# New orders for the three engines of a decoder layer's batch loop, and a gate product one column wider

## The chip, the cores and the metric

One core of a Trainium2 chip runs the whole program. The metric is device time in microseconds (us) of one execution; lower is better. TensorE (PE) multiplies matrices into PSUM, ScalarE (ACT) computes exponentials and copies, VectorE (DVE) reduces and scales, GpSimd (POOL) does small work and some DMAs, and SyncE (SP) issues the other DMAs. Each engine runs its own instructions strictly in the order written, and they wait for each other through semaphores.

## What is computed

Eight sequences of 512 tokens with 256 features pass one decoder layer, all in float32:

```python
x = layernorm(x + self_attention(x))             # 16 query heads of 16, 4 key/value heads
x = layernorm(x + cross_attention(x, ctx))       # 16 heads of 64, causal
x = layernorm(x + ffn(x))

def ffn(x):                                       # x: 4096 x 256
    gu = x @ shared_gate_up_w                     # 256 x 1024
    shared = silu(gu[:, :512]) * gu[:, 512:] @ shared_down_w
    shared = shared * sigmoid(x @ shared_gate_w)  # one column
    logits = x @ gate_w                           # 64 experts
    w, idx = top_k(softmax(logits), 8)            # weights normalized over the 8
    # each expert takes at most 128 tokens, in order of arrival:
    # silu(t @ up[:, :128]) * t @ up[:, 128:] @ down, weighted and summed back
```

## The kernel before, in words

The program has three parts. A first stage does the self-attention of sequence 0. A loop of seven iterations does, in iteration b, the cross-attention and the shared part of the feed-forward of sequence b, and beside them the self-attention of sequence b+1. A last stage does the cross-attention and feed-forward of sequence 7; behind it the 64 experts run over tokens gathered by indirect DMA, and a last layernorm. The first and the last stage have their orders from functions that the change leaves alone.

Inside the loop the order of the work is written out by hand in three tables, `LOOP_TENSOR`, `LOOP_SCALAR` and `LOOP_VECTOR` (lines 125 to 159). A word is a piece of work with its number; the same word in another table is another engine's share of that piece. POOL walks `LOOP_TENSOR` too, but acts only on `k1`, `ln1`, `ln2`, `keys` and `down:1`. The words:

- `Q2:u`, `K2:u`: projections of cross-attention for unit u (two heads), on PE four matmuls; ACT copies with the bias (L1080, L1086), DVE makes the low part (L1168). `V2:n`: half a row tile of values.
- `S2:n`, n = 4u + row tile: scores, 8 matmuls of 128 to 512 columns. DVE takes the row maximum (`S2`, L1173), ACT the exponential (`S2`, L1054), DVE divides by the sum (`R2:n`, L1182). `T2:n`: PE transposes the probabilities into the PSUM tile `T`, of which there is one, so `T2:n` waits until `T2:n-1` was copied out to `pT`: by DVE where n is a multiple of 4, by ACT else (L493). `PV2:u`: values times probabilities, 16 matmuls; ACT evacuates it (L1044).
- `M:g,i`: self-attention scores for the maxima of group g (two matmuls of 48 rows); DVE reduces them (L1293, two instructions). `NT:g`: PE transposes the maxima of a group, ACT casts them to `negrow` (L1092), SP sends them by DMA into the queries. `X:g,i`: scores again, now transposed and with the maxima subtracted; ACT takes the exponential (L1097, two instructions). `PV1:g,k`: values times probabilities, 8 matmuls. `E1`, `SM`, `RS`: copy, sum and division of a group.
- `o2h:n`, `o2:n`: output projection of cross-attention, 16 matmuls each. `ln1`, `norm1`, `ln2`, `norm2`: layernorm on DVE and POOL. `x1T`, `x2T`: transposes of its result.
- `gate:0`: the 64 logits and the shared gate's column, for four row tiles (L946). ACT and then DVE turn it into routing weights (a chain of some ten small DVE instructions, L1237 to L1256). `ug`, `uu`: shared up projections; ACT takes the tanh (L1126), DVE multiplies (L1337, L1343). `down`: the shared down projection. `keys`, `pick`: bookkeeping of which token goes to which expert.

PSUM sets the other waits. All of `M`, `X` and `S2` share the two slots of `S`: a piece takes the slot that the last but one before it used, in the order of `LOOP_TENSOR`, and waits until that was read. The projections and small pieces take turns in the two halves of `G` in the same way.

Of the kernel before, what the change touches and what calls it, by code (L numbers as in the profile page):

```python
# [1482 lines left out]
```

## Time and profile before

| | us |
|---|---|
| median of 3 runs | 2270.59 (2266.5 to 2271.27) |
| the profiled execution's own time | 2264.24 |
| its span, first to last instruction | 2262.5 |
| the seven loop iterations, 137.0 to 1821.9 | 1684.9 |
| one iteration (the third) | 239.7 |
| mean granted TensorE clock over the span | 0.932 |

The profiled execution is 0.3% below the median. A row of the timeline merges equal instructions that follow each other: start, length, engine, line, what is written and read, how many, and in brackets the idle time of the engine before it and what ended that. Rows of windows give, for a stretch, its length, then the busy time (and count) of PE, PE's weight loads, DVE, ACT and POOL, the granted clock, and the DMAs' share and rate.

### The profile page before, as it was taken

What the parts mean: (1) busy time and instruction counts of PE and PEld (TensorE: products, weight loads), DVE (VectorE), ACT (ScalarE), POOL (GpSimd) and SP (SyncE); (2) the same over time, 40 slices, a digit from 0 to 9 for tenths busy, and PEclk for the clock granted to TensorE, in tenths of its full rate; (3) what the DMA queues carried; (4) which work ended last, traced back from release to release, by engine and by line L of the source; (5) the groups of instructions that cost most, each with busy time, mean ns of one, the idle gap of its engine ahead of it and who ended that gap; (6) DMA issues with size and microseconds to landing.
All of it is one profiled execution on the core that took longest, in us unless ns stands there. A gap on an engine that the chain in (4) does not pass through costs nothing.

```text
span 2262.5 us, 33619 instructions
## 1 busy us (share of the span) xinstructions
PE 1945.5 (86%) x10259; PEld 1109.1 (49%) x10259; DVE 1331.9 (59%) x3235; ACT 985.4 (44%) x2361; POOL 272.8 (12%) x257
## 2 busy tenths in 40 slices
PE   5999999989999999989899999899999989755550
PEld 2355545554555455554555455545555455434440
DVE  4457664766476646755576647664766467354334
ACT  1546344644465254625463446444562546212223
POOL 2010001000000001000100010000000000028885
PEclk8799999998999899989999999989998989879995
DMA  7202000200012000200020002000120000049987
GB/s 215 82 29 52 15 13 30 52 24 13 20 34 52 12 11 30 55 18 16 28 54 15 13 30 52 24 13 20 33 54 12 11 1 1 12 136 224 214 194 244
DMA packets 78267, 122.02 MB, mean 54 GB/s; under 512 B 12448, under 2 KB 50592, under 8 KB 77440
## 3 DMA queue, kind: packets, MB, share of 16 engines
q1 hardware_dynamic: 62256, 86.78, 13.6%
q0 software_dynamic: 15824, 32.94, 6.6%
q8 instruction: 93, 1.52, 0.3%
q14 instruction: 94, 0.77, 0.1%
HBM read 82.30 MB, written 37.13 MB: 53 GB/s over the span
## 4 chain that ended last, share of the span: by engine, by line
PE 70%; DMA 9%; DVE 7%; ACT 6%; issue 5%; POOL 2%; SPq 0%; DVEq 0%; ACTq 0%; POOLq 0%
PE G L788 33%; DMA sum<-xT,idx_add 7%; PE G L938 7%; PE T L930 7%; PE S L920 6%; PE T L853 5%; PE S L829 4%; PE S L843 4%; ACT pT L493 2%; DVE negmax L1293 2%; PE G L867 1%; PE G L861 1%; PE S L915 1%; ACT probs L1054 1%; ACT zT L1044 1%
## 5 line engine op out<-in xcount | busy, mean ns | idle before, releaser
L1293 DVE TENSOR_REDUCE negmax<-S 128x1 f32<-128x512 f32 x512 | 325.1, 684 | 150.3 <-PE S L829 143.2
L1097 ACT ACTIVATE pT<-S 128x512 f32<-128x512 f32 x512 | 274.1, 600 | 235.9 <-PE S L843 233.4
L1054 ACT ACTIVATE probs<-S,negmax 128x128 f32<-128x128 f32 (+3 forms) x512 | 266.2, 529 | 81.9 <-DVE negmax L1173 80.9
L1173 DVE TENSOR_REDUCE negmax<-S 128x2 f32<-128x256 f32 (+3 forms) x256 | 209.2, 820 | 65.3 <-PE S L920 65.3
L930 PE MATMUL T<-ident,probs 128*128 128x128 f32 x1280 | 192.4, 282 | 56.7 <-ACT pT L493 39.4
L493 ACT COPY pT<-T 128x512 f32<-128x512 f32 (+2 forms) x192 | 153.8, 801 | 166.4 <-PE T L930 165.3
L930 PEld LDWEIGHTS T<-ident,probs 128*128 128x128 f32 x1280 | 142.4, 142 | 138.0 <-issue 76.5
L920 PE MATMUL S<-k2s,parts 64*128 64x128 f32 (+3 forms) x1536 | 188.6, 351 | 0.0
L788 PE MATMUL G<-wo,zT 128*128 128x256 f32 x768 | 175.0, 385 | 10.9 <-DVE zT L1303 6.0
L1182 DVE TENSOR_SCALAR probs<-probs,rrow 128x128 f32<-128x128 f32 (+3 forms) x512 | 174.8, 384 | 9.1
L938 PE MATMUL G<-pT,v2s 128*64 128x512 f32 (+3 forms) x1024 | 161.3, 459 | 4.9 <-ACT pT L493 4.9
L788 PEld LDWEIGHTS G<-wo,zT 128*128 128x128 f32 x768 | 144.5, 191 | 38.4 <-issue 19.7
L678 POOL TENSOR_SCALAR varps<-mv 128x4 f32<-128x4 f32 x16 | 3.7, 229 | 1256.1 <-DVE mv L1195 1256.1
L788 PE MATMUL G<-x1T,wq 128*128 128x512 f32 x256 | 138.6, 674 | 6.5 <-ACT x1T L1042 6.5
L853 PE MATMUL T<-pT,v1s 128*32 128x512 f32 x1024 | 142.2, 644 | 0.0
L788 PE MATMUL G<-xT,supw 128*128 128x512 f32 x256 | 135.0, 661 | 3.8 <-DVEq L1340 3.3
L920 PEld LDWEIGHTS S<-k2s,parts 64*128 64x128 f32 x1536 | 115.0, 186 | 28.7 <-issue 0.6
L788 PE MATMUL G<-wv,cT 128*128 128x512 f32 x256 | 125.5, 618 | 1.1 <-DVEq L1322 1.1
L788 PE MATMUL G<-cT,wk 128*128 128x512 f32 x256 | 121.9, 603 | 0.0
L938 PEld LDWEIGHTS G<-pT,v2s 128*64 128x64 f32 x1024 | 70.6, 142 | 96.6 <-issue 80.5
L1054 ACT ACTIVATION_READ_ACCUMULATOR probs<-S,negmax 128x1 f32 x512 | 104.9, 205 | 0.0
L743 POOL DMA_INDIRECT sum<-xT,idx_add x64 | 101.9, 1592 | 23.5 <-issue 19.9
(164 smaller groups left out, 2609.3 us busy)
## 6 DMA issues: line engine op xcount, KB each, us to landing
zT<-fn_expert_gate_up_w_dram SPq DMA_DIRECT2D x64, 256.0 KB, 3.3
q_parts<-q1parts SPq DMA_DIRECT2D x32, 256.0 KB, 2.3
pT<-L_ffn_expert_down_w_dram SPq DMA_DIRECT2D x64, 128.0 KB, 3.7
k1st<-k_parts SPq DMA_DIRECT2D x48, 128.0 KB, 4.1
q1st<-q_parts SPq DMA_DIRECT2D x96, 64.0 KB, 4.5
parts<-q_parts SPq DMA_DIRECT2D x96, 64.0 KB, 2.2
token_table<-x2s POOLq DMA_DIRECT2D x8, 640.0 KB, 3.7
xT<-in_x_turned_dram SPq DMA_DIRECT2D x8, 512.0 KB, 4.1
```

The source lines that it names most:

```text
L493: copy(pT[:, u % 2, :, 0:nk, qt * P:(qt + 1) * P], T[:, :, 0:nk * P].rearrange("p j (k n) -> p j k n", k=nk)).then_inc(pt_ready, 1)
L743: pool.indirect_dma_start(out=sums[s % YS], out_offset=bass.IndirectOffsetOnAxis(ap=idx_add[:, s:s + 1], axis=0), in_=yo[:, s % PU, :], in ...
L788: last = nc.tensor.matmul(dst, a, m, start=(i == 0), stop=(i == n - 1))
L853: i = nc.tensor.matmul(T[32 * h:32 * h + 32, g % 2, :], v1s[:, kt, g, :], p1[:, kt, h, :], start=(kt == 0), stop=(kt == NT - 1), skip_grou ...
L920: i = nc.tensor.matmul(banks[j][:, 0:w], parts[rows, u % 2, qpart, qt * P:(qt + 1) * P], k2s[rows, u % 2, kpart, 0:w], start=False, stop=( ...
L930: i = nc.tensor.transpose(T[:, j, kt * P:(kt + 1) * P], probs[:, n % 3, j, kt * P:(kt + 1) * P], ident[:])
L938: i = nc.tensor.matmul(dst[64 * j:64 * j + 64, kt * P:SEQ], v2s[:, kt, h * HD2:(h + 1) * HD2], pT[:, n % 2, j, kt, kt * P:SEQ], start=(kt ...
L1054: nc.scalar.activation(probs[:, n % 3, j, 0:w], s_slot(at, "S2", n)[:, j, 0:w], ACT.Exp, bias=negmax[:, n % 4, j:j + 1], accum_out=rowsum[ ...
L1097: nc.scalar.activation(p1[:, i // 2, 2 * (i % 2) + j, :], s_slot(at, "X", n)[:, j, :], ACT.Exp).then_inc(s_sem(at, "X", n, j), 1)
L1173: nc.vector.tensor_reduce(negmax[:, n % 4, :], s_slot(at, "S2", n)[:, :, 0:w], AX_X, ALU.max, negate=True).then_inc(nm_ready, 1)
L1182: i = nc.vector.tensor_scalar(probs[:, n % 3, j, 0:w], probs[:, n % 3, j, 0:w], rrow[:, n % 4, j:j + 1], None, ALU.mult)
L1293: nc.vector.tensor_reduce(negmax1[:, g % 2, j, i % 2, i // 2:i // 2 + 1], s_slot(at, "M", n)[:, j, :], AX_X, ALU.max, negate=True).then_in ...
```

## The change

The three loop tables get new orders of the same words (216, 139 and 169 of them, each once as before). `gw`, the gate's weights, grows from 65 to 66 columns, the last of them zeros written by POOL at the start, and the gate's results lie 66 columns apart in PSUM. The number of matmuls stays the same.

```diff
--- before.py
+++ after.py
@@ -27,6 +27,7 @@
 FU = FS // P
 FI = 128
 ROW = D + E
+GW = E + 2
 NROW = TOK + CAP
 EPS = 1e-5
 MASKED = -1e30
@@ -123,39 +124,39 @@
 
 
 LOOP_TENSOR = """
-    x1T:0 x1T:1 Q2:0 Q2:1 S2:0 S2:1 S2:2 S2:3 T2:0 K2:2 T2:1 S2:4 Q2:2 T2:2 T2:3 S2:5 S2:6 PV2:0 T2:4 S2:7 q1:0 T2:5
-    S2:8 K2:3 T2:6 Q2:3 S2:9 T2:7 S2:10 T2:8 PV2:1 S2:11 q1:1 T2:9 S2:12 K2:4 T2:10 S2:13 T2:11 Q2:4 S2:14 PV2:2
-    T2:12 S2:15 k1:0 S2:16 T2:13 K2:5 S2:17 T2:14 Q2:5 T2:15 S2:18 PV2:3 T2:16 S2:19 v1:0 S2:20 T2:17 K2:6 T2:18
-    S2:21 Q2:6 T2:19 S2:22 S2:23 T2:20 PV2:4 K2:7 S2:24 T2:21 S2:25 T2:22 T2:23 Q2:7 S2:26 PV2:5 T2:24 S2:27 T2:25
-    S2:28 T2:26 S2:29 S2:30 T2:27 S2:31 T2:28 PV2:6 M:0,0 T2:29 T2:30 T2:31 M:0,1 M:0,2 PV2:7 M:0,3 o2h:0 M:0,4
-    M:0,5 o2:0 o2h:1 M:0,6 M:0,7 o2:1 NT:0 ln2:0 M:1,0 M:1,1 V2:0 V2:1 X:0,0 M:1,2 x2T:0 M:1,3 V2:2 M:1,4 x2T:1
-    M:1,5 X:0,1 M:1,6 X:0,2 gate:0 M:1,7 X:0,3 X:0,4 M:2,0 M:2,1 PV1:0,0 ug:0 uu:0 NT:1 PV1:0,1 X:0,5 X:0,6 M:2,2
-    ug:1 M:2,3 X:0,7 uu:1 keys:0 M:2,4 X:1,0 PV1:0,2 M:2,5 X:1,1 ug:2 M:2,6 V2:3 X:1,2 PV1:0,3 M:2,7 X:1,3 PV1:1,0
-    SM:0 X:1,4 M:3,0 uu:2 NT:2 X:1,5 M:3,1 PV1:1,1 X:1,6 M:3,2 ug:3 X:1,7 M:3,3 uu:3 X:2,0 PV1:1,2 M:3,4 RS:0 X:2,1
-    M:3,5 PV1:1,3 M:3,6 X:2,2 V2:4 M:3,7 X:2,3 down:0 X:2,4 PV1:2,0 SM:1 X:2,5 V2:5 NT:3 PV1:2,1 PV1:2,2 X:2,6 X:2,7
-    down:1 X:3,0 X:3,1 PV1:2,3 RS:1 X:3,2 V2:6 X:3,3 X:3,4 SM:2 PV1:3,0 X:3,5 X:3,6 RS:2 X:3,7 PV1:3,1 PV1:3,2
-    PV1:3,3 SM:3 V2:7 RS:3 o1:0 o1:1 K2:0 K2:1 ln1:0
+    x1T:0 x1T:1 Q2:0 Q2:1 S2:0 S2:1 S2:2 S2:3 T2:0 K2:2 T2:1 Q2:2 S2:4 T2:2 T2:3 S2:5 S2:6 PV2:0 T2:4 S2:7 T2:5 q1:0
+    S2:8 K2:3 T2:6 Q2:3 S2:9 T2:7 S2:10 T2:8 PV2:1 S2:11 T2:9 q1:1 S2:12 K2:4 T2:10 S2:13 T2:11 Q2:4 S2:14 T2:12
+    S2:15 PV2:2 k1:0 T2:13 S2:16 K2:5 T2:14 Q2:5 S2:17 T2:15 S2:18 PV2:3 T2:16 S2:19 S2:20 v1:0 T2:17 K2:6 T2:18
+    S2:21 Q2:6 T2:19 S2:22 S2:23 T2:20 PV2:4 K2:7 T2:21 S2:24 S2:25 T2:22 T2:23 Q2:7 S2:26 PV2:5 T2:24 S2:27 T2:25
+    S2:28 T2:26 S2:29 S2:30 T2:27 S2:31 T2:28 M:0,0 T2:29 T2:30 PV2:6 T2:31 M:0,1 M:0,2 PV2:7 M:0,3 M:0,4 o2h:0 o2:0
+    M:0,5 M:0,6 o2h:1 M:0,7 o2:1 NT:0 M:1,0 M:1,1 V2:0 V2:1 X:0,0 ln2:0 M:1,2 x2T:0 M:1,3 V2:2 M:1,4 x2T:1 X:0,1
+    M:1,5 X:0,2 M:1,6 gate:0 M:1,7 X:0,3 NT:1 PV1:0,0 ug:0 X:0,4 M:2,0 PV1:0,1 uu:0 M:2,1 X:0,5 M:2,2 X:0,6 ug:1
+    X:0,7 M:2,3 uu:1 keys:0 M:2,4 X:1,0 PV1:0,2 X:1,1 M:2,5 ug:2 M:2,6 X:1,2 PV1:0,3 V2:3 M:2,7 X:1,3 SM:0 PV1:1,0
+    X:1,4 M:3,0 uu:2 X:1,5 M:3,1 PV1:1,1 X:1,6 NT:2 M:3,2 ug:3 X:1,7 M:3,3 uu:3 X:2,0 PV1:1,2 M:3,4 M:3,5 RS:0 X:2,1
+    PV1:1,3 X:2,2 M:3,6 V2:4 M:3,7 X:2,3 down:0 SM:1 X:2,4 X:2,5 PV1:2,0 PV1:2,1 NT:3 V2:5 PV1:2,2 X:2,6 X:2,7
+    down:1 X:3,0 X:3,1 PV1:2,3 X:3,2 RS:1 V2:6 X:3,3 X:3,4 SM:2 PV1:3,0 X:3,5 X:3,6 RS:2 X:3,7 PV1:3,1 PV1:3,2
+    PV1:3,3 SM:3 V2:7 RS:3 o1:0 o1:1 K2:0 ln1:0 K2:1
 """
 LOOP_SCALAR = """
-    x1T:0 x1T:1 Q2:0 Q2:1 S2:0 S2:1 S2:2 K2:2 T2:1 S2:3 T2:2 S2:4 T2:3 Q2:2 S2:5 S2:6 PV2:0 T2:5 q1:0 S2:7 K2:3 T2:6
-    S2:8 T2:7 Q2:3 S2:9 S2:10 PV2:1 S2:11 T2:9 q1:1 T2:10 K2:4 S2:12 T2:11 Q2:4 S2:13 S2:14 PV2:2 k1:0 S2:15 T2:13
-    T2:14 K2:5 S2:16 T2:15 S2:17 Q2:5 S2:18 PV2:3 T2:17 S2:19 K2:6 T2:18 S2:20 S2:21 T2:19 Q2:6 S2:22 S2:23 T2:21
-    PV2:4 K2:7 T2:22 S2:24 T2:23 Q2:7 S2:25 PV2:5 S2:26 T2:25 S2:27 S2:28 T2:26 S2:29 T2:27 S2:30 T2:29 S2:31 PV2:6
-    T2:30 T2:31 PV2:7 NT:0 V2:0 X:0,0 x2T:0 V2:2 X:0,1 x2T:1 X:0,2 X:0,3 gate:0 X:0,4 ug:0 X:0,5 X:0,6 NT:1 ug:1
-    X:0,7 X:1,0 keys:0 ug:2 X:1,1 X:1,2 E1:0 X:1,3 X:1,4 X:1,5 NT:2 X:1,6 ug:3 X:1,7 X:2,0 X:2,1 E1:1 X:2,2 X:2,3
-    V2:4 X:2,4 X:2,5 NT:3 V2:5 X:2,6 X:2,7 X:3,0 X:3,1 E1:2 X:3,2 V2:6 X:3,3 X:3,4 X:3,5 X:3,6 X:3,7 E1:3 V2:7 K2:0
+    x1T:0 x1T:1 Q2:0 Q2:1 S2:0 S2:1 S2:2 K2:2 T2:1 S2:3 Q2:2 T2:2 S2:4 T2:3 S2:5 S2:6 T2:5 PV2:0 q1:0 S2:7 T2:6 K2:3
+    S2:8 Q2:3 T2:7 S2:9 PV2:1 S2:10 S2:11 T2:9 q1:1 K2:4 T2:10 S2:12 T2:11 S2:13 Q2:4 S2:14 PV2:2 S2:15 k1:0 T2:13
+    K2:5 T2:14 S2:16 Q2:5 T2:15 S2:17 S2:18 PV2:3 T2:17 S2:19 K2:6 S2:20 T2:18 S2:21 T2:19 Q2:6 S2:22 PV2:4 S2:23
+    T2:21 K2:7 T2:22 S2:24 T2:23 S2:25 Q2:7 S2:26 T2:25 S2:27 S2:28 T2:26 PV2:5 S2:29 T2:27 S2:30 T2:29 S2:31 T2:30
+    T2:31 PV2:6 PV2:7 NT:0 V2:0 X:0,0 x2T:0 V2:2 x2T:1 X:0,1 X:0,2 X:0,3 gate:0 ug:0 X:0,4 NT:1 X:0,5 X:0,6 ug:1
+    X:0,7 X:1,0 X:1,1 keys:0 ug:2 E1:0 X:1,2 X:1,3 X:1,4 X:1,5 NT:2 X:1,6 ug:3 X:1,7 X:2,0 X:2,1 E1:1 X:2,2 V2:4
+    X:2,3 X:2,4 X:2,5 V2:5 NT:3 X:2,6 X:2,7 X:3,0 X:3,1 E1:2 X:3,2 V2:6 X:3,3 X:3,4 X:3,5 X:3,6 X:3,7 E1:3 V2:7 K2:0
     K2:1
 """
 LOOP_VECTOR = """
-    pick:4 Q2:0 S2:0 S2:1 Q2:1 R2:0 R2:1 S2:2 T2:0 S2:3 R2:2 pick:5 R2:3 S2:4 pick:6 K2:2 S2:5 R2:4 S2:6 Q2:2 T2:4
-    R2:5 S2:7 R2:6 q1:0 S2:8 pick:7 R2:7 R2:8 S2:9 K2:3 pick:8 Q2:3 R2:9 S2:10 T2:8 S2:11 R2:10 S2:12 pick:9 R2:11
-    q1:1 S2:13 pick:10 K2:4 R2:12 Q2:4 S2:14 T2:12 R2:13 S2:15 R2:14 pick:11 k1:0 pick:12 R2:15 S2:16 S2:17 K2:5
-    R2:16 S2:18 R2:17 Q2:5 pick:13 T2:16 S2:19 S2:20 R2:18 v1:0 R2:19 K2:6 S2:21 R2:20 pick:14 S2:22 T2:20 Q2:6
-    S2:23 R2:21 R2:22 pick:15 S2:24 R2:23 S2:25 R2:24 K2:7 S2:26 R2:25 Q2:7 T2:24 S2:27 R2:26 S2:28 R2:27 S2:29
-    S2:30 R2:28 R2:29 R2:30 T2:28 S2:31 R2:31 M:0,0 M:0,1 M:0,2 M:0,3 M:0,4 o2:0 M:0,5 M:0,6 M:0,7 o2:1 M:1,0 ln2:0
+    pick:4 Q2:0 S2:0 S2:1 Q2:1 R2:0 S2:2 R2:1 T2:0 S2:3 R2:2 pick:5 S2:4 R2:3 K2:2 S2:5 R2:4 S2:6 R2:5 Q2:2 T2:4
+    pick:6 S2:7 S2:8 R2:6 q1:0 R2:7 pick:7 R2:8 S2:9 K2:3 T2:8 S2:10 R2:9 Q2:3 S2:11 pick:8 R2:10 pick:9 R2:11 S2:12
+    q1:1 R2:12 S2:13 K2:4 pick:10 R2:13 S2:14 Q2:4 T2:12 S2:15 pick:11 R2:14 k1:0 pick:12 S2:16 R2:15 R2:16 K2:5
+    S2:17 Q2:5 S2:18 pick:13 R2:17 S2:19 S2:20 T2:16 v1:0 R2:18 pick:14 R2:19 K2:6 S2:21 R2:20 S2:22 Q2:6 T2:20
+    S2:23 R2:21 pick:15 R2:22 S2:24 S2:25 R2:23 K2:7 R2:24 S2:26 R2:25 Q2:7 T2:24 S2:27 R2:26 S2:28 R2:27 S2:29
+    S2:30 R2:28 R2:29 T2:28 S2:31 R2:30 M:0,0 R2:31 M:0,1 M:0,2 M:0,3 M:0,4 o2:0 M:0,5 M:0,6 M:0,7 o2:1 M:1,0 ln2:0
     M:1,1 norm2:0 V2:1 M:1,2 M:1,3 M:1,4 M:1,5 M:1,6 M:1,7 gate:0 ug:0 M:2,0 M:2,1 uu:0 M:2,2 ug:1 M:2,3 M:2,4 uu:1
-    M:2,5 ug:2 M:2,6 V2:3 M:2,7 SM:0 M:3,0 uu:2 M:3,1 M:3,2 ug:3 M:3,3 uu:3 M:3,4 M:3,5 M:3,6 RS:0 M:3,7 pick:0
-    down:0 SM:1 pick:1 down:1 RS:1 SM:2 RS:2 SM:3 pick:2 RS:3 o1:0 o1:1 ln1:0 K2:0 norm1:0 K2:1 pick:3
+    M:2,5 M:2,6 ug:2 V2:3 M:2,7 SM:0 M:3,0 uu:2 M:3,1 M:3,2 ug:3 M:3,3 uu:3 M:3,4 M:3,5 M:3,6 RS:0 M:3,7 pick:0
+    down:0 SM:1 pick:1 down:1 RS:1 SM:2 RS:2 SM:3 RS:3 pick:2 o1:0 o1:1 ln1:0 K2:0 norm1:0 K2:1 pick:3
 """
 
 
@@ -241,7 +242,7 @@
         wk2 = sb("wk2", [P, DC, H * HD2])
         wv2 = sb("wv2", [P, DC, H * HD2])
         wo2 = sb("wo2", [P, UNITS, D])
-        gw = sb("gw", [P, DC, E + 1])
+        gw = sb("gw", [P, DC, GW])
         supw = sb("supw", [P, DC, 2 * FS])
         sdownw = sb("sdownw", [P, FU, D])
         bq1c = sb("bq1c", [P, DC])
@@ -475,7 +476,7 @@
 
             return [T, G][s % PU // 2][:, s % 2, :]
 
-        CONSTS = 13
+        CONSTS = 14
         W_CROSS = 11
         ROUND_STEPS = 2 * CAP // 8
 
@@ -650,6 +651,7 @@
             nc.gpsimd.memset(found[:], 0.0).then_inc(consts, 1)
             nc.gpsimd.memset(turned[:], 0.0).then_inc(consts, 1)
             pool.wait_ge(consts, 7)
+            nc.gpsimd.memset(gw[:, :, E + 1:GW], 0.0).then_inc(consts, 1)
             nc.gpsimd.affine_select(out=sum_rows[:], in_=sum_rows[:], compare_op=ALU.not_equal, fill=1.0, base=-HD1,
                                     pattern=[[-32, 4]], channel_multiplier=1).then_inc(consts, 1)
 
@@ -946,7 +948,7 @@
                     pe.wait_ge(w_ffn, 16 * 4)
                     dst = bank(at, "gate", 0, ("x2T", 0), ("x2T", 1))
                     for t in range(NT):
-                        i = product(dst[:, t * (E + 1):(t + 1) * (E + 1)], [xT[:, c, t * P:(t + 1) * P] for c in range(DC)],
+                        i = product(dst[:, t * GW:(t + 1) * GW], [xT[:, c, t * P:(t + 1) * P] for c in range(DC)],
                                     [gw[:, c, :] for c in range(DC)])
                     i.then_inc(g_ready, 1)
                 elif kind == "keys":
@@ -1107,10 +1109,10 @@
                 elif kind == "gate":
                     a.wait_ge(gmax_done, at.batch + 1)
                     for t in range(NT):
-                        nc.scalar.activation(gexp[:, t, :], g_bank(at, "gate", 0)[:, t * (E + 1):t * (E + 1) + E], ACT.Exp,
+                        nc.scalar.activation(gexp[:, t, :], g_bank(at, "gate", 0)[:, t * GW:t * GW + E], ACT.Exp,
                                              bias=gneg[:, t:t + 1], accum_out=gsum[:, t:t + 1])
 
-                    nc.scalar.activation(gtmp[:, :, 0], g_bank(at, "gate", 0)[:, 0:NT * (E + 1)].rearrange("p (t e) -> p t e", t=NT)[:, :, E],
+                    nc.scalar.activation(gtmp[:, :, 0], g_bank(at, "gate", 0)[:, 0:NT * GW].rearrange("p (t e) -> p t e", t=NT)[:, :, E],
                                          ACT.Tanh, scale=0.5).then_inc(g_sem(at, "gate", 0), 1)
                 elif kind == "keys":
                     g_written(a, at, "keys", 0)
@@ -1217,7 +1219,7 @@
 
             def gate(at):
                 g_written(v, at, "gate", 0)
-                logits = g_bank(at, "gate", 0)[:, 0:NT * (E + 1)].rearrange("p (t e) -> p t e", t=NT)[:, :, 0:E]
+                logits = g_bank(at, "gate", 0)[:, 0:NT * GW].rearrange("p (t e) -> p t e", t=NT)[:, :, 0:E]
                 nc.vector.tensor_reduce(gneg[:], logits, AX_X, ALU.max, negate=True).then_inc(gmax_done, 1)
                 g_landed(v, at, "gate", 0)
                 v.wait_ge(keyv_done, 1 + at.batch)
```

## Rows read from the trace of the kernel before

**Rows 1.** The page: TensorE over the whole span.
```profile
PE 1945.5 (86%) x10259; PEld 1109.1 (49%) x10259; DVE 1331.9 (59%) x3235; ACT 985.4 (44%) x2361; POOL 272.8 (12%) x257
```

**Rows 2.** Windows: all seven loop iterations as one stretch.
```profile
137.00:1821.90 1684.90, 1578.25 (x8310) 881.12 (x8309) 1062.21 (x2457) 809.28 (x1928) 62.35 (x57) 0.96 0.11 28
```

**Rows 3.** Windows: four stretches of the third iteration, clock fourth from the end.
```profile
626.10:718.72 92.62, 87.83 (x569) 52.84 (x569) 72.73 (x182) 61.32 (x164) 1.21 (x1) 1.00 0.16 38
718.72:731.37 12.65, 10.11 (x59) 5.20 (x59) 7.23 (x15) 5.21 (x12) 0.00 (x0) 0.87 0.23 64
...
761.08:780.00 18.92, 17.37 (x58) 8.61 (x57) 10.31 (x35) 6.38 (x20) 0.83 (x1) 0.65 0.10 35
780.00:858.52 78.52, 75.12 (x373) 38.48 (x373) 38.30 (x76) 35.03 (x69) 2.09 (x4) 1.00 0.03 9
```

**Rows 4.** Timeline of PE, third iteration, around the end of cross-attention.
```profile
714.02 0.88 PE L930 MATMUL T<-ident,probs 128*128 128x128 f32 x6 [0.96 <-DVE probs L1182]
...
718.72 0.41 PE L930 MATMUL T<-ident,probs 128*128 128x128 f32 x2 [0.17 <-ACT pT L493]
719.06 2.38 PE L938 MATMUL G<-pT,v2s 128*64 128x512 f32 x16
...
723.22 0.84 PE L930 MATMUL T<-ident,probs 128*128 128x128 f32 x6 [0.77 <-ACT pT L493]
725.84 1.36 PE L930 MATMUL T<-ident,probs 128*128 128x128 f32 x8 [1.77 <-ACT pT L493]
...
728.30 3.14 PE L938 MATMUL G<-pT,v2s 128*64 128x512 f32 x16
```

**Rows 5.** Timeline of DVE in the same stretch.
```profile
720.61 0.42 DVE L493 COPY pT<-T 128x256 f32<-128x256 f32 x1
720.94 1.22 DVE L1173 TENSOR_REDUCE negmax<-S 128x2 f32<-128x1024 f32 x1
```

**Rows 6.** Timeline of ACT in the same stretch.
```profile
719.50 0.21 ACT L1054 ACTIVATION_READ_ACCUMULATOR probs<-S,negmax 128x1 f32 x1
722.49 0.59 ACT L493 COPY pT<-T 128x512 f32<-128x512 f32 x1 [2.78 <-PE T L930]
```

**Rows 7.** Timeline of PE, third iteration, around the gate.
```profile
758.52 1.01 PE L843 MATMUL S<-q1st,k1st 49*128 49x512 f32 x2
...
761.08 3.67 PE L788 MATMUL G<-gw,xT 128*128 128x65 f32 x16
...
769.07 1.28 PE L829 MATMUL S<-k1st,parts 48*128 48x512 f32 x2 [0.99 <-ACT pT L1097]
...
772.14 4.74 PE L788 MATMUL G<-xT,supw 128*128 128x512 f32 x8
```

**Rows 8.** Timeline of DVE around the gate.
```profile
765.52 1.29 DVE L1293 TENSOR_REDUCE negmax<-S 128x1 f32<-128x512 f32 x2 [4.06 <-PE S L829]
...
774.27 0.17 DVE L1256 TENSOR_SCALAR token_key<-token_key 128x4 f32<-128x4 f32 x1
```

**Rows 9.** Timeline of ACT: the last instruction of the gate.
```profile
768.34 0.19 ACT L1113 ACTIVATE gtmp<-G 128x4 f32<-128x4 f32 x1
```

**Rows 10.** Groups of instructions by line and form: gate and `v1`.
```profile
L788 PE MATMUL G<-gw,xT 128*128 128x65 f32 x128 | 27.9, 405 | 0.8 <-ACT xT L1042 0.8
...
L788 PE MATMUL G<-wv,xT 128*128 128x64 f32 x128 | 16.0, 278 | 0.0
```

**Rows 11.** Windows of PE's gate matmuls alone, second iteration: length, busy, clock.
```profile
521.10:521.66 0.56, 0.54 (x5) 1.00 0.00 0
521.67:524.30 2.63, 2.63 (x13) 0.50 0.02 6
```

**Rows 12.** Windows of `v1`'s matmuls alone, third iteration.
```profile
685.16:687.17 2.01, 2.00 (x16) 1.00 1.11 220
```

**Rows 13.** ACT's cast of `NT:0`, and PE's `X:0,0` behind it.
```profile
748.25 0.26 ACT L1092 CAST negrow<-G 16x128 fp32r<-16x128 f32 x1 [16.07 <-PE G L836]
...
752.64 0.50 PE L843 MATMUL S<-q1st,k1st 49*128 49x512 f32 x2
```

## The prediction, made before the change was run

> **What bounds the kernel.** I read the page first. TensorE is busy for 86% of the span and no other engine for more than 59% [rows 1]. Then the windows of the loop: seven iterations take 1684.9 us, or 240.7 us each, and TensorE is busy for 1578.3 us of them [rows 2]. So the loop is TensorE's queue. What an order can win is its idle time, (1684.9 - 1578.3) / 7 = 15.2 us an iteration, and some of what the low clock costs: the mean grant is 0.96 of full.
>
> Third, windows of the parts of one iteration [rows 3], to see where this lies. The steady part of cross-attention (92.62 us) has 4.8 us of idle at full clock. The last steps of cross-attention, from `T2:28` to the end of `PV2:7`, take 12.65 us and TensorE is idle in 2.5 of them, at clock 0.87. From the gate to `ug:1`, 18.92 us hold 1.55 us of idle and the clock is 0.65: 35% of the stretch is missing clock, the worst place of the loop. The remaining 78.52 us have 3.4 us of idle. The moves that matter are those in the second and the fourth of these stretches. The other six iterations repeat this pattern.
>
> **The 66th column.** The group rows tempt: the gate's matmuls of 65 columns take 405 ns, `v1`'s of 64 columns 278 ns [rows 10], as if the odd width were slow. The windows say otherwise. In the second iteration the first five gate matmuls are issued at full clock in 0.54 us, 0.11 us apart, and the others at clock 0.50, 13 records in 2.63 us, twice as far apart [rows 11]. `v1` has 16 in 2.00 us at full clock, 0.12 us apart [rows 12]. So 64 and 65 columns cost the same at the same clock, and the gate is slow because it runs at half clock. I price the 66th column at 0. The bounds: at most one column more in each of 128 matmuls, 1/65 of 27.9 us = 0.4 us in all; on the other side all of 27.9 - 16.0 = 11.9 us, if width were the cause (a rival below). The reads on ACT and DVE keep their element counts. POOL's new memset runs once, ahead of the first `M`; if it were not hidden behind TensorE's first projections, a mean POOL instruction is 272.8 / 257 = 1.1 us, once [rows 1].
>
> **Moves that change nothing.** `ln1` and `ln2` issue nothing on TensorE, and POOL meets its own words in the old sequence. `T2:2`, `T2:3` and `T2:22`, `T2:23` stay side by side, so the wait for the copy of the one `T` tile stays. The roughly thirty swaps on the three engines between `S2:0` and `T2:28` give ACT and DVE slack (exponentials and divisions come earlier or up to about 2 us later than before, each with its `T2` still behind it). TensorE itself meets the same words with the same neighbours at its waits. I take 0, with bounds of 1 us an iteration to either side out of the 4.8 idle. Behind `ug:1` the swaps keep two pieces between the writes and reads of a slot: 0, within 0.5.
>
> **Move A: `PV2:6` goes from before `M:0,0` to between `T2:30` and `T2:31`.** Before: `T2:28` starts at 718.72, `PV2:6` at 719.06, then TensorE waits 0.77 us for `T2:30` and 1.77 for `T2:31`, which starts at 725.84; `PV2:7` starts at 728.30 [rows 4]. DVE copies `T2:28` only at 720.61, because `R2:30` is ahead of it, and the maxima of `S2:31` start at 720.94 [rows 5]. After, DVE has `T2:28` and `S2:31` ahead of `R2:30`. The walk: copy done by 719.55, maxima by 720.8. `M:0,0` needs the slot that ACT frees at 719.71 [rows 6], so `T2:29` is at 719.8, and ACT's copy of it starts at 720.45 in place of 722.49 [rows 6]. The exponentials of `S2:31` end 1.95 us behind that, at 722.4. DVE: `R2:30` to 721.7, `M:0,0` (1.3 us) to 723.0, `R2:31` to 724.0. TensorE: `T2:30` at 721.7, `PV2:6` 722.45 to 724.75, in the very time in which it would wait, and `T2:31` at 724.75 instead of 725.84. `PV2:7` follows 2.2 us later at full clock, at 726.95, and takes 2.3 in place of 3.1 us. So `M:0,3` comes at 729.25 instead of 731.37: a gain of 2.1 us. If the clock falls all the same, one stretch earlier, `PV2:6` takes the 1.7 us more and the gain is 0.2. I take 1.5. `M:0,4` ahead of `o2h:0` fills the evacuation of `PV2:7` on ACT: 0.5 more (0 to 0.5).
>
> **Move B: `X:0,1` before `M:1,5`, `X:0,2` before `M:1,6`.** `X:0,1` waits for a slot that DVE's queue of maxima holds; the row lasts 1.01 us for two matmuls [rows 7], where `X:0,0`, which waits for nothing, lasts 0.50 [rows 13]. In the new order it takes the slot that was read a piece earlier, and its exponentials on ACT run beside DVE's maxima. Walked through, the gate starts at 760.6 rather than 761.08: 0.4 us (0 to 0.8).
>
> **Move C: `NT:1`, `PV1:0,0` and `ug:0` come before `X:0,4` and `M:2,0`; `PV1:0,1` and `uu:0` between the next.** Before, TensorE stands in its queue behind `X:0,4`, `M:2,0` and `M:2,1` while ACT does the gate's exponentials; `M:2,1` waits until 769.07 and `ug:0` starts at 772.14, 11.06 us behind the gate's start [rows 7]. After, `NT:1` waits for the maxima of `M:1,7` (1.29 us, [rows 8]), then come `PV1:0,0` and `ug:0`. `ug:0` needs the gate's half of `G` read by ACT, which is done at 768.53, 7.45 us behind the gate's start [rows 9], and starts 7.9 behind it. But the pieces put off still have to be done, and now DVE is late: its gate chain ends at 774.44 [rows 8] (0.4 earlier with B), and only then come `ug:0` (0.7) and the maxima of `M:2,0` and `M:2,1` (1.3 each), for which `X:0,5` and `M:2,2` wait. I get `X:0,5` at 776.9, `M:2,2` at 777.7 and `ug:1` at 778.7 with B's 0.4, against 780.00, where [rows 3] cut: C alone gives 0.9. Bounds: +2.5 if the clock comes back one stretch (3.4 us) earlier, -0.8 if it falls once more in the sparse piece from `M:2,1` to `X:0,6`. I take 0.9.
>
> **What is late next.** `NT:3` is now ahead of `V2:5` on TensorE but behind it on ACT, so its cast comes about 2.5 us after it, 4.6 us ahead of `X:3,0`; `NT:0` needed no more than 4.4 us from the cast to `X:0,0` without a wait [rows 13]. It just fits.
>
> **Sum.** 1.5 + 0.5 + 0.4 + 0.9 = 3.3 us an iteration, 23.1 in seven, of the profiled execution's 2264.2: 2241.1. Against the median, 2270.59, which lies 6.3 higher, it is 2247.5: **2247 us**, 1.0% faster. What a measurement of this kernel can tell from no change is about 0.2%, 4.5 us.
>
> **The clock.** The rows: in [rows 3] the clock is below 1 only where small pieces with waits stand close together, and it is at half through the whole gate although TensorE's queue has no gap in those 3.67 us [rows 7]. The Trainium skill, TensorE: Matmul & The Clock Gate (The HAM clock gate), says that the gate's monitor sets the clock by how busy the engine has recently been. By that rule alone fewer waits mean more clock, and the time would be that of the second rival. The trace agrees only in part: busy 17.37 of 18.92 us, and 0.65 of the clock.
>
> **Rivals.**
> - *The clock falls at new places.* In A the sparse piece moves to between `T2:28` and `T2:30`, in C to between `M:2,1` and `X:0,6`. For it: both are as thin as the old ones. A low stretch of 3.4 us costs 1.7 us. One at A and one at C leave -0.1 us an iteration, one alone 1.6: 2259 to 2271.
> - *The clock recovers as well.* No low stretch at A and one less at C: 3.4 us more an iteration, 6.7 x 7 = 47: 2224.
> - *The odd width was the cause after all.* 11.9 us more: 2236. Against it: [rows 11, 12].
> - *Nothing comes of it*: DVE, late by its chain, hands the gain of C back by `keys:0`, and A's falls to 0.2: within 0.2%.
> - *Slower.* In cross-attention `R2` words were put behind `S2` words that wait for TensorE (`R2:6` behind `S2:8`, `R2:1` behind `S2:2`). My closest margin is 0.3 us (`R2:6` ends at 648.0, `T2:6` would start at 648.3, by the same kind of walk). Each miss costs what `T2:26` pays today, 0.96 us [rows 4]. Four in an iteration eat the gain; six make (5.8 - 3.3) x 7 = 17 us, 2288. Against it: DVE is busy only 79% there [rows 3].
>
> **Chances.** The forecast 0.54, clock falls anew 0.17, clock recovers 0.08, width 0.04, nothing 0.09, slower 0.08. Faster by over 0.2%: 0.54 + 0.08 + 0.04 + 0.10 of the 0.17 = 0.76. Within: 0.09 + 0.07 = 0.16. Slower: 0.08. The forecast's own bounds run from 2236 to 2260; the range reaches into the clock cases at both ends, 2222 to 2270.
>
> **What the new profile would show.** A: `PV2:6` directly behind `T2:30`, the step from `T2:28` to `M:0,3` down from 12.65 to about 10.5 us. C: `ug:0` 8 us behind the gate's start, gate to `ug:1` down from 18.92 to about 18.0, DVE's maxima directly behind its gate chain. The gate still 3.2 to 3.7 us at half clock. Wrong would be: the 92.62 us of steady cross-attention changed by over 1 us, a wait for `DVE probs` in it, `X:3,0` waiting for the DMA of `negrow`, or the clock's low stretches longer than now.

## The result, and the profile after

The changed kernel takes 2228.53 us (2224.43 to 2234.88 in four runs), the kernel before 2268.55 beside it: a ratio of 0.9835 with the interval 0.9808 to 0.9861, 40 us less. The prediction was 2247, 23 us less. Later measurements of the change, with more runs, `again` and `orders_65` below, give 34 us less. The profiled execution of the changed kernel is the slowest of its four, 2234.88 us, against 2264.24 for the one read before.

The page of the changed kernel, TensorE over the whole span and its granted clock in 40 slices:
```profile
PE 1927.3 (86%) x10259; PEld 1098.7 (49%) x10259; DVE 1328.1 (59%) x3235; ACT 988.2 (44%) x2361; POOL 272.5 (12%) x258
...
PEclk7599999999999999999999999999999999779995
```
and the clock's line of the kernel before:
```profile
PEclk8799999998999899989999999989998989879995
```

TensorE is still busy for 86% [rows 1], of a shorter span, and the loop's clock no longer drops to 8 every few slices. Windows of the changed kernel: the loop, then of its third iteration the step from `T2:28` to `M:0,3`, the gate to `ug:1`, and `ug:1` to the end of the iteration. The first four answer to [rows 2, 3]; the next two, of the fourth iteration, show what varies.
```profile
144.08:1791.03 1646.95, 1539.34 (x8303) 857.86 (x8302) 1056.33 (x2455) 811.60 (x1926) 60.40 (x56) 0.98 0.11 29
...
714.52:725.13 10.61, 9.15 (x58) 4.87 (x58) 7.21 (x15) 5.22 (x12) 0.00 (x0) 1.00 0.28 77
754.27:770.07 15.80, 12.14 (x58) 5.24 (x57) 10.91 (x36) 5.71 (x19) 0.83 (x1) 1.00 0.12 43
...
770.07:849.33 79.26, 75.87 (x373) 38.28 (x373) 38.13 (x76) 35.30 (x68) 2.08 (x4) 0.98 0.03 8
...
948.67:960.87 12.20, 10.73 (x59) 5.61 (x59) 7.22 (x15) 5.33 (x12) 0.00 (x0) 0.86 0.23 67
990.00:1005.80 15.80, 12.14 (x59) 5.25 (x58) 10.91 (x36) 5.71 (x19) 0.83 (x1) 1.00 0.12 43
```
The same loop in the kernel before, cut at the same records:
```profile
138.11:1821.06 1682.95, 1576.40 (x8304) 880.40 (x8303) 1060.62 (x2455) 808.86 (x1926) 60.42 (x56) 0.96 0.11 28
```
The loop is 36.0 us shorter (1682.95 - 1646.95). TensorE's idle time in it did not fall: 106.6 us before (1682.95 - 1576.40), 107.6 after. In step A it did, from 2.54 to 1.46 us; but from the gate to `ug:1` it rose from 1.55 to 3.66, since at full clock the pieces end sooner and TensorE waits longer for the other engines. What fell is its busy time, for the same matmuls, and the clock rose from 0.96 to 0.98: the stretches at half clock sum to 150.2 us of the loop before and to 64.8 after. But busy time is not all clock, as the last section shows, so the account goes by stretches, each the mean of seven iterations, in us (from `o1:0` to the end an iteration takes 12.42 in both):

| stretch | before | after | gain | predicted |
|---|---|---|---|---|
| `x1T:0` to `S2:0` | 7.74 | 6.76 | 0.98 | 0 |
| `S2:0` to `T2:28` | 92.63 | 92.58 | 0.05 | 0 |
| `T2:28` to `M:0,3` (A) | 12.87 | 11.55 | 1.32 | 1.5 |
| `M:0,3` to the gate (`M:0,4`, B) | 29.63 | 29.18 | 0.45 | 0.9 |
| gate to `keys:0` (C) | 23.43 | 21.97 | 1.46 | 0.9 |
| `keys:0` to `o1:0` | 61.71 | 60.83 | 0.88 | 0 |
| sum | | | 5.14 | 3.3 |

5.14 x 7 = 36.0. The first stage, whose orders are unchanged, took 6.0 us longer in this profiled execution (144.08 against 138.11); windows of its first 138.11 us, before and then after, show a lower clock in it, and the same kernel reached its loop at 138.44 us in the profile of `again`, so this is not the change's doing:
```profile
0.00:138.11 138.11, 105.25 (x424) 47.55 (x425) 57.19 (x101) 44.50 (x83) 22.55 (x37) 0.83 0.40 121
```
```profile
0.00:138.11 138.11, 109.66 (x411) 48.91 (x412) 53.98 (x90) 42.67 (x80) 19.81 (x35) 0.74 0.44 121
```
The timeline of TensorE in the changed kernel at move A, answering to [rows 4]:
```profile
714.52 0.41 PE L932 MATMUL T<-ident,probs 128*128 128x128 f32 x2
...
717.52 0.87 PE L932 MATMUL T<-ident,probs 128*128 128x128 f32 x6 [0.88 <-DVE probs L1184]
718.33 2.37 PE L940 MATMUL G<-pT,v2s 128*64 128x512 f32 x16
720.63 1.09 PE L932 MATMUL T<-ident,probs 128*128 128x128 f32 x8
...
722.83 2.37 PE L940 MATMUL G<-pT,v2s 128*64 128x512 f32 x16 [0.44 <-ACT pT L494]
```
`PV2:6` lies between `T2:30` and `T2:31`, and the wait of 1.77 us for `T2:31` is gone. `T2:30` still waits, 0.88 us, but for DVE and no longer for ACT's copy; 0.44 us have come ahead of `PV2:7`, which takes 2.37 us where it took 3.14.

The timeline around the gate, answering to [rows 7]:
```profile
754.27 2.00 PE L790 MATMUL G<-gw,xT 128*128 128x66 f32 x16
...
758.16 0.27 PE L838 MATMUL G<-ident,negmax 128*16 128x128 f32 x1 [1.23 <-DVE negmax L1295]
758.36 1.06 PE L855 MATMUL T<-pT,v1s 128*32 128x512 f32 x8
759.80 1.98 PE L790 MATMUL G<-xT,supw 128*128 128x512 f32 x4 [0.37 <-ACT gtmp L1115]
...
767.61 1.10 PE L845 MATMUL S<-q1st,k1st 49*128 49x512 f32 x2 [1.64 <-DVE negmax L1295]
...
770.07 3.18 PE L790 MATMUL G<-xT,supw 128*128 128x512 f32 x4
```
The gate is at full clock, 2.00 us in place of 3.67, and `ug:0` follows it 5.53 us behind instead of 11.06. In the second iteration, where the gate is at half clock as before, it is 8.04 us; the prediction said 8. `X:0,5` waits 1.64 us for DVE, and the clock falls later, under `ug:1`: 3.18 us where `ug:0` takes 1.98. `X:3,0` has no wait in front of it, so the cast of `NT:3` comes in time, as forecast.

### The profile page after: what moved, and what is told of

Its sections match the earlier page's. It is cut to its first block, busy times and chain, and to the rows that moved or that the text cites. A ratio compares the mean times of both kernels' runs of the same rounds, so it can differ in the third digit from the quotient of the medians.

```text
span 2233.2 us, 33641 instructions
## 1 busy us (share of the span) xinstructions
PE 1927.3 (86%) x10259; PEld 1098.7 (49%) x10259; DVE 1328.1 (59%) x3235; ACT 988.2 (44%) x2361; POOL 272.5 (12%) x258
## 4 chain that ended last, share of the span: by engine, by line
PE 68%; DVE 10%; DMA 8%; issue 7%; ACT 4%; POOL 2%; DVEq 0%; SPq 0%; POOLq 0%; ACTq 0%
PE G L790 31%; DMA sum<-xT,idx_add 7%; PE T L932 7%; PE G L940 7%; PE S L922 6%; PE T L855 5%; PE S L845 4%; PE S L831 4%; ACT pT L494 2%; DVE negmax L1295 2%; PE G L869 2%; PE G L863 1%; PE S L917 1%; DVE negmax L1175 1%; POOL v2s L732 1%
## 5 line engine op out<-in xcount | busy, mean ns | idle before, releaser
L790 PE MATMUL G<-x1T,wq 128*128 128x512 f32 x256 | 122.8, 607 | 6.4 <-ACT x1T L1044 6.4
```

What stands on the lines that cost most here:

```text
L790: last = nc.tensor.matmul(dst, a, m, start=(i == 0), stop=(i == n - 1))
```

## The experiments

Each kernel differs from one of the two by what is shown. Those called *only* are the kernel before, with its 65 columns, and one stretch of the three tables in the new order.

### The width and the orders apart

`w66`: the old tables, the gate's product and `gw` at 66 columns.
```diff
-        gw = sb("gw", [P, DC, E + 1])
+        gw = sb("gw", [P, DC, GW])
```


> The orders of before with the 66-column gate alone. Width has no price (my theory): the ratio to before is 1.000 within its interval, every gate matmul is 0.11 us behind the last at full clock and 0.21 at half, as with 65 columns, and the gate still runs at half clock for most of its length. Rival, the odd width is slow: 12 us less (ratio 0.995) and gates of 2.0 us. Rival, the width acts on the clock and not on the matmul: gates at full clock where they were at half before, 10 to 20 us less.

`orders_65`: the new tables at 65 columns.
```diff
-        gw = sb("gw", [P, DC, GW])
+        gw = sb("gw", [P, DC, E + 1])
```


> The changed kernel with the gate at 65 columns. Width has no price: the ratio is that of the change, 0.9835 within 0.002, 2226 to 2235 us. If the width acts on the clock: gates at half clock in all iterations, 10 us or more above the changed kernel.

`again`: the changed kernel once more.

> The changed kernel once more, beside the three that follow. 0.983 to 0.985 of before. The single moves alone gave 14, 11, 16, 7 and 12 us in the loop, 59 together, the whole change 36. Clock theory: the loop's time goes with the length of its half-clock stretches, which this run shows again near 65 us against 150, their places other than in the first profile of the same kernel.

Measured: `w66` 2264.40 us, ratio 1.0005 (0.9992 to 1.0019); `orders_65` 2231.62, 0.9848 (0.9836 to 0.9861); `again` 2231.04, 0.9843 (0.9822 to 0.9865). The loops of `w66`, `orders_65` and `again`, in windows:
```profile
140.10:1822.98 1682.88, 1576.55 (x8303) 880.86 (x8303) 1060.95 (x2455) 808.24 (x1926) 60.35 (x56) 0.96 0.11 28
```
```profile
139.53:1784.85 1645.32, 1538.03 (x8304) 855.16 (x8303) 1055.83 (x2455) 811.09 (x1926) 60.35 (x56) 0.98 0.11 29
```
```profile
138.44:1787.21 1648.77, 1543.83 (x8303) 859.98 (x8303) 1055.52 (x2455) 811.48 (x1926) 60.44 (x56) 0.98 0.11 29
```
The loop of `w66` equals the loop before to 0.1 us. No effect of the width is seen, within the interval of `w66`; the orders are the effect. Half clock takes 61.4 us of the loop of `orders_65`. In `again` it takes 75.1, in the first profile of the same kernel 64.8, and the two loops differ by 1.8 us: so much one profile differs from the next.

### The parts of the orders, one at a time

`only_A`, the stretch from `T2:28` to `M:0,3` on all three engines; on TensorE:
```diff
- T2:28 PV2:6 M:0,0 T2:29 T2:30 T2:31 M:0,1 M:0,2 PV2:7
+ T2:28 M:0,0 T2:29 T2:30 PV2:6 T2:31 M:0,1 M:0,2 PV2:7
```


> Before with move A alone (PV2:6 behind T2:30, with DVE's and ACT's part of it). Waits theory: T2:28 to M:0,3 falls from 12.64 to 10.6 us where the clock stays up and to 12.2 where it falls, 0.4 to 2.0 us an iteration, so 3 to 14 us in all. Clock theory (most of the whole gain is shorter half-clock stretches, and these come from the stretch around the gate): A gives 5 us or less, since the gate's stretch is as before.

`only_OB`, the stretch from there to the gate (`M:0,4` ahead of `o2h:0`, and move B):
```diff
- x2T:1 M:1,5 X:0,1 M:1,6 X:0,2 gate:0
+ x2T:1 X:0,1 M:1,5 X:0,2 M:1,6 gate:0
```


> Before with the new order from o2h:0 to the gate alone (M:0,4 ahead of o2h:0, X:0,1 and X:0,2 ahead of their M). Waits theory: 0.45 us an iteration, 3 us in all, ratio 0.999. Clock theory: the exchange of X:0,1 and M:1,5 makes the stretch ahead of the gate denser, so the clock no longer falls there in some iterations: 10 us or more, gates of 2.0 us in some iterations.

`only_C`, the gate to `uu:1`:
```diff
- gate:0 M:1,7 X:0,3 X:0,4 M:2,0 M:2,1 PV1:0,0 ug:0 uu:0 NT:1
+ gate:0 M:1,7 X:0,3 NT:1 PV1:0,0 ug:0 X:0,4 M:2,0 PV1:0,1 uu:0
```


> Before with the new order from the gate to keys:0 alone. Waits theory: 0.9 to 1.1 us an iteration at the same clock, 6 to 8 us in all. Clock theory: the half-clock stretch at the gate, 13.7 us before, is one step (3.4 us) shorter, 1.7 us more an iteration: 14 to 19 us in all. If the sparse piece from M:2,1 to X:0,6 makes the clock fall again: about 0 to 7 us.

`only_X`, all swaps of cross-attention ahead of `T2:28`, such as:
```diff
- T2:12 S2:15 k1:0 S2:16 T2:13 K2:5 S2:17 T2:14
+ T2:12 S2:15 PV2:2 k1:0 T2:13 S2:16 K2:5 T2:14
```


> Before with the new order from the loop's start to T2:28 (R2:29, S2:30 on the other engines) alone. I priced these thirty swaps at 0. Waits theory: ratio 1.000 within 0.002, S2:0 to T2:28 stays at 92.6 us (92.2 in the changed kernel where the clock holds). Clock theory: the same, unless the start of the stretch changes its low clock: within 5 us.

`only_DE`, everything behind `keys:0`, such as:
```diff
- down:0 X:2,4 PV1:2,0 SM:1 X:2,5 V2:5 NT:3 PV1:2,1 PV1:2,2
+ down:0 SM:1 X:2,4 X:2,5 PV1:2,0 PV1:2,1 NT:3 V2:5 PV1:2,2
```


> Before with the new order from keys:0 to the end of the iteration alone. I priced it at 0; the changed kernel has 0.68 us less from down:0 to o1:0 in every iteration. Waits theory: 0.7 us an iteration, 5 us in all, ratio 0.998. If x1T to S2:0 (0.98 us shorter in the changed kernel) belongs to it: 11 us. Clock theory: this last one is the phase of the clock, not this order, so 5 us.

| run | median us | ratio to before | loop saves against the 1682.95 before, us | half clock in the loop, us |
|---|---|---|---|---|
| `only_A` | 2251.89 | 0.9957 (0.9942 to 0.9972) | 13.8 | 133.1 |
| `only_OB` | 2257.48 | 0.9967 (0.9950 to 0.9985) | 10.9 | 126.3 |
| `only_C` | 2249.62 | 0.9942 (0.9926 to 0.9957) | 15.9 | 109.2 |
| `only_X` | 2258.68 | 0.9968 (0.9955 to 0.9980) | 6.8 | 139.9 |
| `only_DE` | 2250.31 | 0.9933 (0.9920 to 0.9945) | 11.6 | 136.5 |
| all together | 2228.53 | 0.9835 (0.9808 to 0.9861) | 36.0 | 64.8 |

Every part helps alone, by 0.3% to 0.7%, but the five loops save 59.0 us in sum and 36.0 together. The loops are of one profiled execution each; the medians say the same, 56.7 us in sum and 34 to 40 together. What a part gains at its own place is in part given back, or added to, by low stretches elsewhere. A length shows it: the mean of the third to the seventh iteration is 240.4 us before and 235.4 in the changed kernel (235.5 in `again`), and in the five parts, in the table's order, 238.9, 238.4, 238.6, 239.0 and 238.9, all within 0.6 us. Why five unlike parts end so near to each other no run shows.

Windows of `only_A`: its loop, then the steps A and gate to `ug:1` of the third iteration.
```profile
138.66:1807.84 1669.18, 1571.83 (x8304) 880.00 (x8303) 1060.76 (x2455) 808.46 (x1926) 60.31 (x56) 0.96 0.11 28
...
714.41:725.02 10.61, 9.16 (x59) 4.87 (x59) 7.21 (x15) 5.21 (x12) 0.00 (x0) 1.00 0.27 77
754.71:773.64 18.93, 17.39 (x59) 8.61 (x58) 10.32 (x35) 6.37 (x20) 0.83 (x1) 0.65 0.10 35
```
Here step A keeps full clock in all seven iterations: 12.65 to 10.61 is a gain of 2.04 us, where the walk said 2.1. The gate to `ug:1` stays as before, but `x1T:0` to `S2:0` grows from 7.74 to 8.28 us in the mean of seven, as six iterations lose 6.8 us to half clock there, where before they alternated between 6.8 and 3.4.

The loop of `only_OB`:
```profile
142.78:1814.86 1672.08, 1567.05 (x8304) 875.99 (x8303) 1060.70 (x2455) 807.60 (x1926) 60.33 (x56) 0.96 0.11 28
```
Of its 10.9 us the edited stretch gives 0.50 us an iteration (29.63 to 29.13), 3.5 in all, as the waits said. The other 7.4 lie where nothing was edited, above all behind the gate (23.43 to 22.70, gate to `keys:0`), where the low stretch starts later in some iterations and is 3.4 us shorter in four.

Windows of `only_C`, the loop and the gate to `ug:1`:
```profile
139.70:1806.79 1667.09, 1558.62 (x8303) 869.95 (x8303) 1059.83 (x2455) 809.40 (x1926) 60.39 (x56) 0.97 0.11 28
...
756.12:773.90 17.78, 16.12 (x59) 7.49 (x58) 10.35 (x35) 6.29 (x20) 0.83 (x1) 0.72 0.11 38
```
C gives 18.92 - 17.78 = 1.14 us here, of 0.9 predicted, and the low stretch at the gate ends 3.4 us earlier (10.2 us in place of 13.7). Over its seven iterations gate to `keys:0` saves 11.1 us and `x1T:0` to `S2:0` 5.9, and step A loses 1.5.

Windows of `only_X`, `S2:0` to `T2:28` and step A in its old order:
```profile
628.63:720.85 92.22, 87.61 (x570) 52.69 (x569) 72.37 (x182) 61.67 (x164) 1.28 (x1) 1.00 0.18 38
720.85:732.44 11.59, 8.61 (x59) 4.69 (x59) 7.23 (x15) 5.21 (x12) 0.00 (x0) 1.00 0.26 70
```
The swaps give 0.4 us (92.62 to 92.22), nearly half of it the wait of 0.17 us ahead of `T2:28` [rows 4]. `T2:23` now waits for DVE instead of ACT's copy, 1.00 us where it was 1.01, and `T2:26`'s wait grows by 0.06 us to 1.02. That is all that the `R2` words cost. By chance the old order of A runs at full clock here, 11.59 us. So of A's 2.04 us, 0.98 is the shorter order (11.59 - 10.61) and 1.06 the clock that it no longer loses. The stretch itself accounts for 2.9 us of the loop's 6.8; I had expected none, and the rest is low clock saved at places that were not edited.

Windows of `down:0` to `o1:0`, in the kernel before and then in `only_DE`:
```profile
813.36:846.09 32.73, 31.16 (x184) 17.39 (x182) 10.32 (x24) 16.93 (x33) 0.76 (x1) 1.00 0.05 17
```
```profile
809.59:841.63 32.04, 30.47 (x183) 17.24 (x182) 9.23 (x21) 16.30 (x33) 0.77 (x1) 1.00 0.05 18
```
Both are at full clock with 1.57 us idle, and the new order is 0.69 us shorter. I had priced it at nothing. With the pieces ahead of `down:0` the edited part saves 0.88 us an iteration, 6.2 of the loop's 11.6; most of the rest is 4.1 at `x1T:0` to `S2:0`, which was not edited.

### C taken back

`no_C`: the changed kernel with the old order from the gate to `uu:1`.
```diff
- gate:0 M:1,7 X:0,3 NT:1 PV1:0,0 ug:0 X:0,4 M:2,0 PV1:0,1 uu:0
+ gate:0 M:1,7 X:0,3 X:0,4 M:2,0 M:2,1 PV1:0,0 ug:0 uu:0 NT:1
```


> The changed kernel with the old order from the gate to keys:0. Waits theory (parts add up): it gives back 6 to 8 us of the 40, about 2236. Clock theory: the old order holds the clock at half for 13.7 us once it has fallen, but if the fall ahead of the gate is cured by the other parts it has little to hold: 8 to 17 us given back, 2237 to 2246.

Measured: 2226.18 us, 0.9830 (0.9818 to 0.9843), no slower than with C (2231.04 in `again`, 2231.62 in `orders_65`), where 2236 to 2246 were expected. A window of the third iteration, gate to `ug:1`:
```profile
749.85:767.63 17.78, 15.47 (x58) 6.67 (x57) 11.02 (x36) 5.87 (x19) 0.83 (x1) 0.81 0.10 37
```
Once the other parts let the gate keep full clock (in six of seven iterations here), the old order takes 17.78 us, 6.8 of them at half clock behind the gate, and C's order 15.80. Yet the loops are equal, 1647.2 us against 1647.0. C's order has full clock up to `ug:1` in four of seven iterations, and `keys:0` in the mean comes 0.42 us earlier (21.97 against 22.39), but the step at `T2:28` takes 11.55 in place of 11.08. What C gains at one place the clock takes at another: the mean of the third to the seventh iteration is 235.3 us without C and 235.4 with it. In the whole change C is worth nothing that these runs can see.

### Three further versions

`ug1`: the changed kernel, with `ug:1` put where TensorE waits for DVE, on TensorE between `M:2,1` and `X:0,5`, and on ACT ahead of `X:0,5`.
```diff
- uu:0 M:2,1 X:0,5 M:2,2 X:0,6 ug:1
+ uu:0 M:2,1 ug:1 X:0,5 M:2,2 X:0,6
```


> The changed kernel with ug:1 moved up, from behind X:0,6 to before X:0,5, where TensorE waits 1.6 us for DVE. Waits theory: 1.2 to 1.6 us an iteration, 8 to 11 us below the changed kernel. Clock theory: as much or more, since the fall of the clock at ug:1 (3.1 us for its four matmuls instead of 1.9) goes too: up to 3 us an iteration, 20 us. If waits filled at one place only come up at the next (DVE is late by its gate chain): 0.

`fills`: `ug1`, and three more waits in cross-attention and before the gate filled in the same way (`V2:2` on ACT too).
```diff
- T2:2 T2:3 S2:5
+ T2:2 S2:5 T2:3
...
- T2:22 T2:23 Q2:7
+ T2:22 Q2:7 T2:23
...
- x2T:0 M:1,3 V2:2
+ V2:2 x2T:0 M:1,3
```


> The same, and S2:5 put between T2:2 and T2:3, Q2:7 between T2:22 and T2:23, V2:2 ahead of x2T:0, each where TensorE waits about 1 us. Waits theory: 0.8, 1.2 and 0.9 us an iteration more than ug1, 20 us in all, about 2200. If only the clock counts: these stand in stretches at full clock, so little beyond their waits; and if T2:23 and x2T:0 behind the filler are then late for ACT, nothing.

`fills_no_C`: `fills` with the old order from the gate to `uu:1`, so `no_C` with the last three fillers and without the move of `ug:1`.

> The changed kernel with the old order from the gate to keys:0 and with the last three fillers, without ug:1's. No_C was 0.983 of before, like the change itself. Waits theory: 2.9 us an iteration below no_C, 20 us, near 2206. It beats fills only if the old order at the gate holds the clock better.

Measured: `ug1` 2222.29 us, 0.9815 (0.9788 to 0.9842); `fills` 2233.32, 0.9852 (0.9831 to 0.9873); `fills_no_C` 2224.25, 0.9815 (0.9792 to 0.9838). `ug1` has the lowest median of all kernels here; that it beats the changed kernel by 6 to 9 us is not settled by the intervals, which overlap. Its loop supports it, 10.3 us shorter: 7.6 of them from the gate to `keys:0`, 6.6 at step A, which keeps full clock in all seven iterations, 2.4 in cross-attention, and 6.3 lost at `x1T:0` to `S2:0`. Windows of `ug1`, the loop, and the gate to `ug:1` in the fourth iteration:
```profile
142.44:1779.13 1636.69, 1538.18 (x8304) 857.80 (x8303) 1055.66 (x2455) 808.76 (x1926) 60.34 (x56) 0.98 0.11 29
...
989.96:1002.46 12.50, 10.01 (x53) 4.41 (x52) 7.72 (x30) 4.42 (x16) 0.43 (x1) 1.00 0.00 1
```
and its timeline behind that, where `ug:1` now takes 1.98 us and not 3.18:
```profile
1001.17 0.50 PE L831 MATMUL S<-k1st,parts 48*128 48x512 f32 x2
1002.46 1.98 PE L790 MATMUL G<-xT,supw 128*128 128x512 f32 x4 [0.78 <-DVEq L1342]
```
Windows of `fills`: the loop, and `S2:0` to `T2:28` of the third iteration.
```profile
143.12:1796.21 1653.09, 1571.30 (x8303) 875.84 (x8303) 1057.75 (x2455) 806.52 (x1926) 60.32 (x56) 0.96 0.11 29
623.15:714.14 90.99, 87.41 (x570) 52.83 (x569) 72.53 (x182) 61.31 (x164) 0.84 (x1) 1.00 0.19 39
```
The fills do what they were made for: the loop is idle for 81.8 us against 98.5 in `ug1`, and steady cross-attention falls from 92.22 to 90.99. Still the loop is 16.4 us longer: half clock was granted for 139.9 us of it, against 58.0. A part of the smaller idle time is itself the low clock's work, since longer pieces cover waits. The Trainium skill, TensorE: Matmul & The Clock Gate (What's actually happening), says that the clock follows how busy the engine has recently been. Summed over the loop the trace does not bear this out: the engine with less idle time got the lower clock, 0.96 against 0.98.

The loop of `fills_no_C`:
```profile
138.53:1782.17 1643.64, 1560.55 (x8304) 874.98 (x8303) 1058.04 (x2455) 807.53 (x1926) 60.44 (x56) 0.96 0.11 29
```
Its three fillers take the idle time of `no_C` from 101.0 to 83.1 us and the loop only from 1647.2 to 1643.6, as the half clock in it grows from 75.1 to 119.5 us. Both `fills` and `fills_no_C` had been expected near 2200 us; the expectations priced the waits at one clock.

## Why the prediction was right or wrong

**The number.** 2228.5 us lies in the stated range, but below the forecast's own bounds of 2236 to 2260, and nearer to the rival "the clock recovers as well" (2224, chance 0.08) than to 2247. The range holds it because it reached into the clock cases, not because the walk gave it. The sign rests on the walk; what came on top of its 23 us does not.

**What bounds the kernel.** Right: the loop is TensorE's queue, and the second and fourth stretches moved most. The step that failed is the reading of what an order can win. I took mainly TensorE's idle time for it, 15.2 us an iteration, and that did not fall (106.6 to 107.6 us); what the low clock costs I named, but priced only at A and C.

**The 66th column at 0.** Right (`w66`, `orders_65`).

**Moves that change nothing.** Wrong in size. The swaps ahead of `T2:28` are worth 0.4 us at the same clock in `only_X`; in the changed kernel's mean only 0.05 is left, since a low stretch under `S2:2` falls into two of its seven iterations. Those behind `keys:0` are worth 0.88 us, 6.2 in seven iterations, and I had bounded them by 0.5; what I had left out is the price of a change between unlike pieces, in the last section.

**Move A.** The walk was right: 2.04 us where the clock holds, as in `only_A`, and the shape of the timeline as described. In three of the changed kernel's seven iterations the clock holds; in the others it falls for 3.4 us and the gain is about 0.4 to 0.9. The mean of 1.32 stands against the 1.5 that I took.

**`M:0,4` and move B.** The first was over-priced. `M:0,3`, `M:0,4` and `o2h:0` together take 4.48 us in the third iteration in place of 4.91, but `M:0,7`, now alone between `o2h:1` and `o2:1`, gives 0.2 of it back. B gave 0.32 there (`x2T:1` to the gate 3.49 before, 3.17 after), of 0.4. The mean of both is 0.45, of 0.9.

**Move C.** The mechanism was right: `NT:1` waits for the maxima of `M:1,7`, `ug:0` follows ACT's last gate instruction, DVE's maxima come right behind its gate chain, and `X:0,5` waits for them. With the gate at half clock it gave 1.14 us where 0.9 was predicted (`only_C`). That the gate would stay at half clock was wrong for four of seven iterations. Over all seven, gate to `keys:0` fell by 1.46 on average, but that is not C's doing alone: without C it fell by 1.04 (22.39 in `no_C`), and the loop was as short. The fall of the clock in the sparse piece up to `X:0,6`, given as a bound, came in just those four iterations, one piece later.

**The clock.** This is the largest of the mis-sized terms. I counted the low clock's changes only inside A and C. It also left `x1T:1`, where every iteration but the first had lost 3.4 or 6.8 us to half clock before: 0.98 us an iteration, 6.9 in all. The four windows of [rows 3] do not hold that stretch; in the third iteration it reads, before and after:
```profile
618.86:626.10 7.24, 6.42 (x17) 2.92 (x17) 3.55 (x8) 1.76 (x3) 3.46 (x2) 0.76 0.42 139
```
```profile
614.15:621.04 6.89, 4.95 (x17) 2.28 (x17) 3.46 (x8) 2.49 (x4) 3.13 (x2) 1.00 0.46 153
```
The rivals "falls at new places" and "recovers as well" both happened, and the second outweighed the first. Its reason, that fewer waits mean more clock, is not what the loop shows: the clock rose while the idle time stayed. The prediction also said that the other six iterations repeat the third; in fact they alternate: at half clock from just ahead of the gate [rows 7], and from five matmuls into it [rows 11].

**Sum.** 23.1 us predicted, 36.0 measured in the loop. The missing 12.9 are `x1T` 6.9, behind `keys:0` 6.2, C 3.9 and the swaps 0.4, less 1.3 for A and 3.2 for `M:0,4` and B. Of the 19 us by which 2247 was too high, these are 12.9 and the lower median of the kernel before 2.0; the last 4 lie within the 10 us over which the changed kernel's own runs scatter. The later measurements, 34 us less in place of 40, leave no such rest.

**The slower rival and the odd width** did not happen; the wait for `DVE probs`, named as a sign of being wrong, was there before as well [rows 4], so it could not serve as one; the moved `R2` words cost 0.06 us an iteration in `only_X`, where the rival wanted four misses of 0.96.

**What stays open.** What makes the clock fall at a given piece. A window of the kernel before, the 3.40 us ahead of the fall at the gate:
```profile
757.20:760.60 3.40, 3.10 (x15) 1.60 (x14) 2.91 (x5) 2.21 (x4) 0.00 (x0) 1.00 0.02 5
```
TensorE was busy for 91% of it, and yet half clock followed at 760.6 for 13.7 us. Where it falls also depends on more than the order: iterations of one execution, with the same words, fall at different pieces. In `only_A` all from the second on fall at the same two, in the kernel before they alternate between two patterns. That the length of an iteration sets the pattern fits this, but no run changed that length alone.
